# Moving an integer-to-bf16 conversion from ScalarE to VectorE, and re-distributing a weight-magnitude reduction over two stages

**Trace summary.** One profiled execution on the slowest core, in us unless ns is written; L12 is line 12 of the kernel. 1 busy time (PEld: TensorE's weight loads), 2 busy tenths in 40 slices (PEclk: granted clock), 3 DMA queues, 4 the chain that ended last, 5 costly groups with the idle time before them and its releaser, 6 DMA issues. The chain is left out here.

```text
span 3687.6 us, 29689 instructions; the slowest of 8 cores (3639.7 to 3687.6 us)
## 1 busy us (share of the span) xinstructions
PE 2502.5 (68%) x9525; PEld 1088.6 (30%) x9525; DVE 1843.2 (50%) x1685; ACT 1861.6 (50%) x1591; POOL 151.9 (4%) x283
## 2 busy tenths in 40 slices
PE   2433443599799999999999995346556633767673
PEld 1211221133344444444444442122222211333231
DVE  2334334488445444444554545345455544555565
ACT  4776776487466666666666662533434311111111
POOL 0000000011000000000000000000000000000000
PEclk9999999655899999999999997678788865888885
DMA  3131110398445555554544450554544335333313
GB/s 109 57 108 64 57 57 23 111 337 281 143 137 139 144 146 138 156 140 138 139 141 137 138 149 28 182 154 129 173 139 135 103 114 160 91 92 103 114 57 125
DMA packets 92614, 469.16 MB, mean 127 GB/s; under 512 B 12924, under 2 KB 13004, under 8 KB 58060
## 3 DMA queue, kind: packets, MB, share of 16 engines
q1 hardware_dynamic: 54412, 282.69, 25.2%
q0 software_dynamic: 38048, 184.57, 16.5%
HBM read 381.20 MB, written 85.98 MB: 127 GB/s over the span
## 5 line engine op out<-in xcount | busy, mean ns | idle before, releaser
L1502 PE MATMUL ps_f<-w2s,qhs 128*128 128x512 bf16 x2816 | 678.0, 406 | 446.3 <-DVE f_half L1521 294.8
L1061 PE MATMUL ps_a<-qx,w1q 128*128 128x512 bf16 x2816 | 625.5, 380 | 90.0 <-DVE hbuf L1106 78.1
L1069 PE MATMUL ps_b<-qx,w3q 128*128 128x512 bf16 x2816 | 622.1, 379 | 0.0
L1502 PEld LDWEIGHTS ps_f<-w2s,qhs 128*128 128x128 bf16 x2816 | 287.9, 103 | 838.4 <-issue 608.3
L1521 DVE TENSOR_TENSOR f_half<-f_half,ps_f 128x1024 f32<-128x1024 f32 x320 | 390.7, 1221 | 197.9 <-PE ps_f L1502 192.1
L1061 PEld LDWEIGHTS ps_a<-qx,w1q 128*128 128x128 bf16 x2816 | 273.5, 98 | 434.1 <-issue 113.8
L1069 PEld LDWEIGHTS ps_b<-qx,w3q 128*128 128x128 bf16 x2816 | 275.5, 98 | 332.3
L1400 ACT ACT_TABLE_LOAD x44 | 56.5, 1283 | 600.4 <-DVE fscr L1382 599.1
L1094 ACT ACT_TABLE_LOAD x88 | 112.9, 1283 | 445.4 <-DVE fscr L1085 445.4
L1382 DVE TENSOR_TENSOR fscr<-hbuf,shB 128x1024 int32<-128x1024 f32 x88 | 107.8, 1225 | 289.0 <-DMA hbuf<-h_scr 274.9
L604 PE MATMUL ps_ip<-xnTc,inprojT_sb 128*96 128x256 f32 x256 | 145.7, 673 | 117.4 <-DVE xnTc L571 117.4
(11 more groups left out here) (201 smaller groups left out, 3063.4 us busy)
## 6 DMA issues: line engine op xcount, KB each, us to landing
wstg<-w1L SPq DMA_DIRECT2D x44, 1024.0 KB, 11.6
wstg<-w3L SPq DMA_DIRECT2D x44, 1024.0 KB, 13.9
w2m<-w2T SPq DMA_DIRECT2D x88, 512.0 KB, 6.1
h_scr<-hbuf POOLq DMA_DIRECT2D x88, 512.0 KB, 4.2
hbuf<-h_scr POOLq DMA_DIRECT2D x88, 512.0 KB, 7.0
wstg<-w2T SPq DMA_DIRECT2D x30, 1024.0 KB, 9.2
wstg<-w1L POOLq DMA_DIRECT2D x22, 1024.0 KB, 10.8
wmst<-w1L POOLq DMA_DIRECT2D x22, 1024.0 KB, 10.6
```

What stands on the lines that cost most here:

```text
L1061: t.matmul(ps_a[pu][:, j * 512:(j + 1) * 512], w1q[par][:, cc * 128:(cc + 1) * 128], qx[:, cc * L + th * HALF + j * 512: cc * L + th * HAL ...
L1069: inst = t.matmul(ps_b[pu][:, j * 512:(j + 1) * 512], w3q[par][:, cc * 128:(cc + 1) * 128], qx[:, cc * L + th * HALF + j * 512: cc * L + t ...
L1502: inst = t.matmul(ps_f[pu][:, j * 512:(j + 1) * 512], qhs[sp][:, k * HALF + tt * 128: k * HALF + (tt + 1) * 128], w2s[sp][:, k * C + ch * ...
```

**Old kernel.**

| what | value |
|---|---|
| median of 3 runs | 3673.12 us (3660.87 to 3681.0) |
| the profiled execution | 3689.27 us, span 3687.6 us |
| first stage, chunks | from 26.9 us (first load of x) to 640.7 us |
| convolution and projections | 641.2 to 709.3 us |
| scan over 16 states | 709.6 to 933.2 us |
| finalising the weight means | 933.8 to 941.1 us |
| PE busy / granted clock, 0 to 380 us | 135.89 us / 1.00 |
| PE busy / granted clock, 380 to 790 us | 214.52 us / 0.85 |
| L595 on ACT, table load + conversion | 128 times 1283 ns + 417 ns |
| L585 on DVE | 128 times 425 ns |

**Computes.**

```python
xn = _layernorm(x)
s  = mamba(xn)      # layer norm, in_proj (2048 -> 96), conv, silu, x_proj, dt_proj,
                    # selective scan over 16 states, out_proj, + residual
g  = silu(bitlinear(silu(bitlinear(xn, w1)) * bitlinear(xn, w3), w2))
x  = x + s * g      # x: (8, 2048, 2048), hidden 5632
...
def act_quant(x):
    scale = 127.0 / jnp.clip(jnp.max(jnp.abs(x), axis=-1, keepdims=True), EPS)
    return jnp.clip(jnp.round(x * scale), -128.0, 127.0) / scale
def weight_quant(w):
    scale = 1.0 / jnp.clip(jnp.mean(jnp.abs(w)), EPS)
    return jnp.clip(jnp.round(w * scale), -1.0, 1.0) / scale
```

**Patch.** The conversion to bf16 becomes a second VectorE instruction behind the multiplication, so ScalarE takes no part in the column steps and VectorE no longer waits for it. The three units of the weight reduction at the end of each chunk are gone (24 units); they are summed in the second stage: 4 behind the silu, 16 instead of 8 ahead of the scan, 5 instead of 4 in each of the first four scan states, 4 in each of the others. Before, the 88 units ran out after state 13; after it, they last through state 15.

```diff
@@ ph01, column step cc of chunk e
                     if cc == 0:
                         v.wait_ge(s_v.h, bc1c)
-                        if prev_qcp is not None:
-                            v.wait_ge(s_a.h, prev_qcp)
-                    if cc >= 1:
-                        v.wait_ge(s_a.h, qcp[cc - 1])
-                    s_v.inc(v.tensor_tensor(
+                    v.tensor_tensor(
                         qint[:, 0:ET],
                         xnTc[:, cc % 2 * ET:(cc % 2 + 1) * ET], sxB[:],
-                        ALU.mult))
+                        ALU.mult)
                     v.drain()
-                ev2 = s_v.v
-
-                @blk.scalar
-                def _(sc):
-                    sc.wait_ge(s_v.h, ev2)
-                    s_a.inc(sc.activation(
+                    s_v.inc(v.tensor_copy(
                         qx[:, cc * L + e * ET:cc * L + (e + 1) * ET],
-                        qint[:, 0:ET], AF.Copy))
-                    sc.drain()
-                qcp[cc] = s_a.v
+                        qint[:, 0:ET]))
+                    v.drain()
+                qcp[cc] = s_v.v
...
                 v.wait_ge(s_t.h, ipd)
-                v.wait_ge(s_a.h, qcp[NCC - 1])
                 v.tensor_tensor(fscr1[0:D, 0:ET], ps_ip[:], r2B[:], ALU.mult)
...
-            emit_means(blk, 2, "scalar")
-            emit_means(blk, 1, "vector")
             if e + 2 < NE:
                 emit_xdma(e + 2)
@@ attn
         ud = s_a.v
+        emit_means(blk, 4, "scalar")
...
-        emit_means(blk, 8, "scalar")
+        emit_means(blk, 16, "scalar")
...
-            mbody = emit_means(blk, 4, "scalar", defer=True,
+            mbody = emit_means(blk, 5 if n < 4 else 4, "scalar", defer=True,
                                pre_incs=(1 if n + 3 < NST else 0))
```

More of the change, by code:

```diff
@@ L377, in build_core_program @@
     tr_cons = {2: None, 3: None}
-    prev_qcp = None
     with nc.Block("ph01") as blk:
@@ L610, in build_core_program @@
             tp_last[e] = ipmm[NCC - 1]
-            prev_qcp = qcp[NCC - 1]
             ipd = ipmm[NCC - 1]
```

**Forecast.** Two waits were taken to bound the first stage: VectorE's for ScalarE's conversion inside a chunk, and its gap between chunks. Losing 104 us there and paying back 20 us in the scan gave 84 us, hence 3593 us, range 3560 to 3635.

**Effect.** Change in run time: -1.8%.

The kernel after the change takes 3602.8 us (median of 10 runs, 3589.64 to 3728.62) against 3678.41 us before (10 runs). The ratio is 0.9817, 95% interval 0.979 to 0.9843: faster by 67 us, between 58 and 77 us. The two medians lie 76 us apart because they also contain runs in a slow state of the chip, which the ratio leaves out.

A forecast was written before the change was run, and what follows sets the result against it.

The forecast's parts named there:

- The sum: Whole kernel: first stage loses about 104 us, the scan pays back 20 us, so 84 us faster, taken as 3593 us.
- the large term: First stage: it loses about 104 us, within chunks, between chunks and at its end.
- A column step gains only 0.07 us: Column steps, first stage: without the conversion wait, the copy, matmul and transpose loop remains, 2.25 us against 2.31 us.
- the stall behind the second statistics: Inside each chunk of the first stage: the stall behind the statistics, about 3 us per chunk, goes.
- The gaps between chunks go, about 71 us, and 2 us at the end: First stage: ScalarE runs the next statistics during column steps; seven gaps of 10.4 us go, and 2 us at the end.
- The added VectorE conversion, estimated at 0.5 us with its gap, fits into the idle time: Column steps, first stage: the added VectorE copy, an estimated 0.5 us, fits into VectorE's idle 1.17 us.
- The second stage pays back 20 us: Scan and after: moved units cost about 10 us through late exps and about 10 us ahead of the final reduction.
- The late exps: Scan: five units in a state and sixteen ahead make the exps of states 3 to 7 late, an estimated 10 us.
- four units behind the last accumulation: End of the second stage: the last four units wait for the last accumulation, about 10 us ahead of the final reduction.
- The way to slower: First stage: granted only 0.50, TensorE's 1.5 us per step doubles, +190 us, for 3780 us; slower by over 0.5%: 0.05.

**Why the prediction was right.**

- **The outcome.** The kernel became 67 us faster by the ratio of 0.9817 (medians 3678.41 and 3602.8 us); 3593 us had been forecast, in a range of 3560 to 3635 us. The main cause: ScalarE, freed from the 128 conversions, computes the next chunk's statistics while the column steps of the present one run, so VectorE no longer stands still between chunks. That gap fell from 10.4 to 0.2 us; the first stage fell by 100.6 us, and the second grew by 37.3 us, since it took over 24 weight tiles. With the conversion moved alone the first stage still fell by 77 us, to 560 to 564 us, and with all three units of a chunk kept there on ScalarE by 97 us. With the units moved alone the first stage fell by 43 us, the second grew by 40 us, and the kernel took 0.9962 of its time before.
- **The sum.** It was 104 - 20 = 84 us, and the two stages gave 63 us: the first stage fell 3 us short of its forecast and the second stage cost 17 us more. 84 us off the 3673.12 us known then are 3589 us, not the 3593 us stated; nothing explains the 4 us. The mechanism and the large term hold; that the time lies within 10 us of the forecast is in part luck, since 63 us off 3673 us would have been 3610 us.
- **A column step gains only 0.07 us.** Right in substance: it gained nothing. The step was 2.31 us with a 1.24 us wait for ScalarE, and it is 2.31 us with a 1.00 us wait for TensorE. Two waits of nearly equal length had stood side by side; the loop of copy, matmul and transpose was the second. Taking 162.1 us of waits for the conversion off the first stage's list added 83 us to the wait for the transposes (36.7 to 119.8 us). What was gained within a chunk is the stall behind the second statistics, 3.0 us (39.1 to 36.1 us from the first copy to the end of the steps), 24 us in all against the 31 us forecast for steps and stall together.
- **The gaps between chunks go, about 71 us, and 2 us at the end.** Right: 10.4 to 0.2 us, seven times, is 71 us, and the end of the stage came 2.5 us closer. The first stage was forecast to fall by 104 us and fell by 100.6 us. With the 24 us within the chunks this leaves 3 us that the prediction did not have: the first chunk's statistics are ready at 49.7 us in place of 52.6 us. In the three kernels that load four weight tiles beside the first chunk of x (before, and the two that keep units in the first stage) they are ready at 51.3 to 51.9 us on the mean of the cores; in the three that do not, at 47.9 to 49.0 us.
- **The added VectorE conversion, estimated at 0.5 us with its gap, fits into the idle time.** Right, with room: it takes 0.29 us, not the 0.42 us of the copy and the multiplication, and VectorE still idles 1.00 us a step.
- **The second stage pays back 20 us: the term that was mis-sized.** It paid back 37 us. The late exps were forecast at 10 us and moved the last accumulation by 7.8 us. The error is in the other half: the sum let ScalarE catch up after state 3 and charged only four units behind the last accumulation, 10 us. But ScalarE began the exp for state 7 at 720.1 us, 34 us behind the accumulation that releases it, and a share of four units with an exp then took 12.6 us against 13.65 us for a scan state, so that it was still 18 us late when it began its last four units, and the stage ended 30 us behind the last accumulation. The prediction had the price nearly right, 3.1 us for a unit (a tile of 1.049 MB at 330 GB/s takes 3.2 us), but by that price four units leave only about 1 us of a state in which to catch up. Halving the bytes of the loads brought the stage from 329.9 to 302.2 us and left exactly the forecast 10 us; the backlog is one of transfers. A running total of bytes would have shown it: of the 88 tiles, 8 are loaded when the scan begins, and the first buffer is free again at 614.6 us; the other 80 are 83.9 MB, 254 us at the 330 GB/s that the scan moved before the change, which gives 869 us as an estimate. The last unit's load was there at 866.6 us, while the last accumulation was done at 840.4 us.
- **The rest of the kernel.** The two stages give 63 us, the measured ratio 67 us with an interval of 58 to 77. The stages behind, which the change does not touch, took 2709 us on the mean of the cores in the profile after and 2722 us before. Whether some of these 13 us belong to the change is open: the same part took 2709 to 2724 us in the profiles of the four kernels with parts of the change exchanged, so one execution of each does not tell.
- **The way to slower: the first stage is granted only 0.50 and its TensorE work doubles, for 3780 us.** It did not happen: the granted clock was 1.00 from 26 to 540.5 us, one of its two levels, and the other, 0.50, in the scan, before and after. The work that would have doubled was also put too low, at 1.5 us per step: the matmul pair and the transposes of a step take 1.14 and 0.63 us at 1.00.
- **What the change leaves on the table.** With the conversion moved and the three units per chunk kept in the first stage, all on ScalarE, the first stage takes 541 to 545 us and the second 293 us: 3583.11 us, 20 us less than the whole change by the medians (34 us by the stages). The Trainium skill, DMA: Bandwidth & Descriptors (Bandwidth), gives about 358 GB/s as the share of the memory that a core gets when both cores of its domain stream. The trace agrees in kind: the busiest window of the scan before the change moved 346 GB/s at a DMA share of 1.00, and with 24 more tiles moved into that stage it grew by 37 us. One stretch of the second stage moves nothing: from 586 to 610 us, ahead of the scan, the transfers stand at 0 GB/s, since all four buffers are loaded and ScalarE, after 20.8 us of waiting for VectorE, is busy with the step sizes and the first exps until 611 us. No run here puts units there.

**What to carry to other kernels.**

Before you credit a removed wait with its length, look for the second-longest chain of the same step: 162 us of waits for the conversion vanished here and the step stayed at 2.31 us, while the engine that was freed earned 71 us at another place, by running ahead into the next chunk. Background work belongs where both its engine and its transfers have room: after the change the first stage moves 33 GB/s and leaves ScalarE idle for 39 us in each chunk but the first, while the scan already ran at a DMA share of 0.99 between 800 and 840 us before it. Count a stage's bytes against its length as a running total; a stream that has fallen behind catches up only at the difference between two rates.

**What was not expected of the hardware.**

- The int32 to bf16 conversion of 128x256 took 0.293 us on VectorE, against 0.425 us for the float32 copy out of PSUM and the multiplication of the same shape. On ScalarE it had taken 0.417 us and a table load of 1.283 us in front of every one of the 128, though the conversions ran one behind the other with the same function. The Trainium skill, ScalarE: Activation LUTs (What ACT_TABLE_LOAD costs), gives the same 1283 ns; its rule that a load is due at a switch to a different set does not cover these 128. In this program a load stands in front of the first activation of each separately emitted piece of ScalarE code, while four unit sums within one piece share one: in the last stage, where conversions are emitted in pairs, 88 of them have 44 loads.
- TensorE was granted 1.00 in the first stage, where it is busy for 240 of 514 us, and 0.50 through the whole scan, where it is busy for 220 of 232 us with float32 matmuls of 16 contraction rows.
